# A routed layer on one core: the eight pads of the experts written by one indirect transfer, and the table of tiles computed with one tile per partition

**Trace summary.** The page is one execution under the profiler, slowest core; times in us unless marked ns, Lnnn a source line. Parts: engine busy times, 40 slices in busy tenths (PEclk is TensorE's granted clock), DMA queues, the critical chain, the costliest instruction groups (busy, mean ns, idle before and its releaser), DMA issues.

```text
span 416.8 us, 13745 instructions
## 1 busy us (share of the span) xinstructions
PE 314.3 (75%) x3993; PEld 255.5 (61%) x3994; DVE 273.1 (66%) x1084; ACT 220.2 (53%) x656; POOL 220.8 (53%) x367
## 2 busy tenths in 40 slices
PE   1689987877878877878752079999999999999300
PEld 1356655545545545555441079999999998999300
DVE  4758987787787887876467425555555555555286
ACT  2478866665576566665430135555555555555131
POOL 2413366756656656656667105555555554555352
PEclk9999999999999999999995569999999999999755
DMA  7933321212212110000001212222222222221196
GB/s 204 304 113 108 114 90 65 78 40 77 76 43 80 61 57 29 21 28 29 25 29 47 71 44 64 64 64 63 63 64 65 63 67 56 61 60 56 55 355 197
DMA packets 40157, 33.85 MB, mean 81 GB/s; under 512 B 4998, under 2 KB 32936, under 8 KB 40112
## 3 DMA queue, kind: packets, MB, share of 16 engines
q1 hardware_dynamic: 35216, 24.58, 20.2%
q0 software_dynamic: 4320, 8.43, 6.3%
q10 hardware_dynamic: 576, 0.26, 0.3%
HBM read 17.95 MB, written 15.77 MB: 81 GB/s over the span
## 4 chain that ended last, share of the span: by engine, by line
PE 39%; issue 26%; ACT 13%; DVE 5%; DMA 4%; SPq 2%; another core or an unknown queue 1%; DVEq 1%; POOL 0%; ACTq 0%; POOLq 0%
PE main_scores L704 15%; PE main_scores L690 15%; ACT qT L520 5%; ACT probs L527 5%; PE max_scores L681 2%; DVE x_all L913 2%; DVE x_all L917 2%; PE main_scores L623 1%; DMA choice_rows<-y_s,dest 1%; PE mixed L598 1%; ACT oS L532 1%; DMA yc<-choice_rows 1%; ACT xn2T L512 1%; DMA expert_rows<-pad 1%
## 5 line engine op out<-in xcount | busy, mean ns | idle before, releaser
L474 POOL DMA_INDIRECT choice_rows<-y_s,dest x71 | 78.8, 1109 | 81.6 <-DVE y_s L894 46.5
L545 ACT ACTIVATE hT<-main_scores,ex_cur 128x128 f32<-128x128 f32 x284 | 81.2, 369 | 70.5 <-PE main_scores L690 69.7
L772 DVE TENSOR_REDUCE negmax<-max_scores 128x8 bf16<-128x1024 f32 x64 | 77.9, 1217 | 32.6 <-remote 21.7
L527 ACT ACTIVATE probs<-main_scores 128x1024 f32<-128x1024 f32 x64 | 62.0, 1021 | 45.7 <-issue 43.2
L690 PE MATMUL main_scores<-xtT,ex_cur 128*128 128x128 f32 x568 | 78.5, 282 | 1.5 <-DVE xtT L886 1.5
L704 PE MATMUL main_scores<-w_sb,hT 128*128 x568 | 79.2, 283 | 0.4 <-ACT hT L545 0.4
L431 POOL DMA_INDIRECT expert_rows<-xrow,slot_i x64 | 64.2, 1003 | 16.8 <-issue 16.1
L690 PEld LDWEIGHTS main_scores<-xtT,ex_cur 128*128 128x128 f32 x568 | 70.6, 195 | 3.3 <-DVE xtT L886 1.9
L704 PEld LDWEIGHTS main_scores<-w_sb,hT 128*128 128x128 f32 x568 | 69.6, 193 | 1.7 <-issue 0.6
L884 DVE COPY ex_cur<-ex_sb 128x644 f32 x71 | 35.3, 497 | 49.4 <-issue 35.4
L458 POOL TENSOR_TENSOR rstd<-ve,neg_half 128x1 f32<-128x1 f32 x32 | 17.7, 554 | 53.2 <-DVE ve L757 52.9
(11 more groups left out here) (132 smaller groups left out, 473.2 us busy)
## 6 DMA issues: line engine op xcount, KB each, us to landing
xt<-expert_rows SPq DMA_DIRECT2D x71, 64.5 KB
choice_rows<-zeros SPq DMA_DIRECT2D x16, 256.0 KB
yc<-choice_rows SPq DMA_DIRECT2D x16, 256.0 KB, 5.4
ex_sb<-in_L_ffn_W_dram SPq DMA_DIRECT2D x4, 512.0 KB, 4.7
w_sb<-in_L_ffn_W_dram SPq DMA_DIRECT2D x4, 512.0 KB, 4.4
out_dram<-x_all SPq DMA_DIRECT2D x8, 256.0 KB, 3.8
x_all<-in_x_dram SPq DMA_DIRECT2D x5, 384.0 KB, 6.2
ctx_all<-in_ctx_dram SPq DMA_DIRECT2D x5, 384.0 KB, 6.2
```

The costliest lines, as they stand in the source:

```text
L474: nc.gpsimd.indirect_dma_start(y_dram, bass.IndirectOffsetOnAxis(ap=dest[:, v, :], axis=0), y_s[:, v, :], None, bounds_check=last_row, oob ...
L527: nc.scalar.activation(probs[:, b % 2, 2 * g:2 * g + 2, :].rearrange("p g k -> p (g k)"), E_ALL[:, 1024 * g:1024 * g + 1024], ACT.Exp, sca ...
L545: last = nc.scalar.activation(hT[:, v % 2, c, :], H_BANK[v % 2][:, c * P:c * P + P], ACT.Gelu, bias=ex_cur[:, v, FF + D + c:FF + D + c + 1])
L772: V.tensor_reduce(negmax[:, m % 3, 2 * h:2 * h + 2, 0:J], S_ALL[:, :].rearrange("p (g j k) -> p g j k", g=2, j=J), AX.X, ALU.max, negate=T ...
```

**Starting point.**

- median of 3 runs: 418.43 us (417.49 to 420.23)
- the profiled execution: 418.9 us, its span 416.8 us
- granted TensorE clock, mean of the span: 0.932
- busy: PE, PEld: 314.3 us (75%), 255.5 us (61%)
- busy: DVE, ACT, POOL: 273.1 us (66%), 220.2 us (53%), 220.8 us (53%)

**Task.**

```
x = x + tanh(g_xattn) * attention(ctx, ctx, layernorm(x), w_out, b_out)
xt = layernorm(x).reshape(4096, 128)
gates = softmax(xt @ Wg)                       # 8 experts
idx1, idx2 = best, second best expert of each token
pos1 = place among the first choices of idx1   # cumsum over tokens
pos2 = place among the second choices of idx2, after all its first choices
keep1, keep2 = pos1 < C, pos2 < C
xe[idx1, pos1] += xt * keep1 ;  xe[idx2, pos2] += xt * keep2
ye = gelu(xe @ W1 + b1) @ W2 + b2              # per expert
out = ye[idx1, pos1] * w1 * keep1 + ye[idx2, pos2] * w2 * keep2
x = x + tanh(g_ffn) * out
```

**Change tried.** Five things change.

1. The 8 pads are one indirect transfer issued by GpSimd behind its last routed rows. `pad` holds 8 pad rows on each of 128 partitions (4128 bytes each); 16 partitions serve one expert, and `pad_slot` is the word of `expert_rows` at which a partition's 8 rows begin. For a full expert the pads go to a spare place behind the buffer instead of behind its run, so that nothing has to wait for the routed rows before the pads are written. SyncE waits for rows, spare block and pads before it loads the first tile.
2. `write_pads` is gone from SyncE's and ScalarE's queues.
3. The tables are computed on 128 partitions, tile t on partition t, so that each line works on 1 to 16 numbers per partition (one on 128) in place of up to 568 on one partition. Most lines come in pairs that don't depend on each other, of which only the last is waited for.
4. The two columns of the table come back to one partition through two transposes of TensorE and one copy of VectorE (`tab_i`).
5. Constants move: four instructions leave GpSimd's `constants()` in step 0, six are in `pad_constants()` after step 5; VectorE has ten in `table_constants()` at the start of step 7, in place of one in step 2.

The diff, cut (the declarations of the tables' buffers are left out):

```diff
-    xs_dram = nc.dram_tensor("expert_rows", [PAD_ROW + P, ROW], F32, kind="Internal").ap()
+    xs_dram = nc.dram_tensor("expert_rows", [PAD_ROW + P + E * P, ROW], F32, kind="Internal").ap()
-        pad = sb("pad", [P, ROW])
+        pad = sb("pad", [P, PR, ROW])
-        def write_pads(eng, experts):
-            eng.wait_ge(pad_tab_done, 1)
-            ends = [eng.value_load(pad_tab[0:1, e:e + 1], min_val=0, max_val=PAD_ROW) for e in experts]
-            for u in range(NX):
-                eng.wait_ge(row_out[u], 32 * (B // NX))
-            for r in ends:
-                eng.dma_start(xs_dram[bass.ds(r, P), :], pad[:, :]).then_inc(pads_out, 16)
...
-            sp.dma_start(xs_dram[PAD_ROW:PAD_ROW + P, :], pad[:, :]).then_inc(pads_out, 16)
-            write_pads(sp, range(0, E, 2))
+            sp.wait_ge(pad_set, 1)
+            sp.dma_start(xs_dram[PAD_ROW:PAD_ROW + P, :].rearrange("(p r) d -> p (r d)", r=PR),
+                         pad[0:P // PR, :, :].rearrange("p r d -> p (r d)")).then_inc(spare_pad_out, 16)
             sp.wait_ge(table_done, 1)
-            first_rows = [... for v in range(4)]
-            sp.wait_ge(pads_out, 16 * (E + 1))
-            for v in range(4):
+            first_rows = [... for v in range(2)]
+            for u in range(NX):
+                sp.wait_ge(row_out[u], 32 * (B // NX))
+            sp.wait_ge(spare_pad_out, 16)
+            sp.wait_ge(pads_out, 16)
+            for v in range(2):
                 sp.dma_start(xt[:, v, :], xs_dram[bass.ds(first_rows[v], P), :]).then_inc(xt_loaded[v], 16)
+            for v in range(2, 4):
+                r = sp.value_load(row_tab[0:1, v:v + 1], min_val=0, max_val=PAD_ROW)
+                sp.dma_start(xt[:, v, :], xs_dram[bass.ds(r, P), :]).then_inc(xt_loaded[v], 16)
...
+            pool.wait_ge(pad_tab_done, 1)
+            nc.gpsimd.indirect_dma_start(xs_dram.rearrange("r (d one) -> (r d) one", one=1), bass.IndirectOffsetOnAxis(ap=pad_slot[:, 0:1], axis=0),
+                                         pad[:, :, :].rearrange("p r d -> p (r d)"), None).then_inc(pads_out, 16)
...
-            write_pads(act, range(1, E, 2))
             act.wait_ge(gexp_ready, 1)
...
+            pe.wait_ge(tab_ready, 1)
+            for c in range(2):
+                last = nc.tensor.transpose(M0[0:1, c * P:c * P + P], tab[:, c:c + 1], ident[:, :])
+            last.then_inc(tab_psum, 1)
             pe.wait_ge(table_done, 1)
...
+            V.tensor_tensor(row_end[:, :], last_first, first_max[:, :], ALU.min)
+            link(V.tensor_tensor(kept[:, :], last_first, last_second, ALU.subtract))
+            V.tensor_scalar(n_kept[:, :], kept[:, :], -1.0, float(CAP), ALU.add, ALU.min)
+            link(V.tensor_scalar(nt_i[:, :], kept[:, :], float(P - 2), float(CAP + P - 1), ALU.add, ALU.min))
...
+            V.tensor_scalar(pad_slot[:, :], pad_sum[:, :], part_f[:, 2:3], float(ROW), ALU.add, ALU.mult).then_inc(pad_tab_done, 1)
...
+            V.tensor_scalar(tab[:, 1:2], tile_r2[:, :], left[:, 0:1], float(PAD_ROW), ALU.mult, ALU.add).then_inc(tab_ready, 1)
+            dve.wait_ge(tab_psum, 1)
+            V.tensor_copy(tab_i[:, :], M0[0:1, 0:2 * P]).then_inc(table_done, 1)
```

More of the change, by code:

```diff
@@ L57, in flamingo_layer @@
     ROW = D + 1
+    PR = P * E // P
+    assert P % PR == 0 and E * (P // PR) == P
     NZ = K * T // (4 * P)
@@ L182, in flamingo_layer @@
-        row_tab = sb("row_tab", [1, NT], I32)
-        pad_tab = sb("pad_tab", [1, E], I32)
+        kept = sb("kept", [P, E])
+        n_kept = sb("n_kept", [P, E])
+        nt_i = sb("nt_i", [P, E], I32)
+        nt_sh = sb("nt_sh", [P, E], I32)
+        nt_f = sb("nt_f", [P, E])
+        pair_i = sb("pair_i", [P, E, E], I32)
+        earlier = sb("earlier", [P, 2, E, E])
+        t_mul = sb("t_mul", [P, 2, E, E])
+        t_edge = sb("t_edge", [P, 2, E])
+        first_max = sb("first_max", [P, E])
@@ new lines, in flamingo_layer @@
+        row_end = sb("row_end", [P, E])
+        spare = sb("spare", [P, E])
+        full = sb("full", [P, E])
+        to_spare = sb("to_spare", [P, E])
+        moved = sb("moved", [P, E])
+        pad_end = sb("pad_end", [P, E])
+        part_i = sb("part_i", [P, 1], I32)
+        part_e = sb("part_e", [P, 1], I32)
+        part_low = sb("part_low", [P, 1], I32)
+        part_f = sb("part_f", [P, 3])
+        expert_f = sb("expert_f", [P, E])
+        pad_mine = sb("pad_mine", [P, E])
+        pad_sel = sb("pad_sel", [P, E])
@@ new lines, in flamingo_layer @@
+        pad_sum = sb("pad_sum", [P, 1])
+        pad_slot = sb("pad_slot", [P, 1], U32)
+        r_start = sb("r_start", [P, E])
+        r_off = sb("r_off", [P, E])
+        r_step = sb("r_step", [P, E])
+        tile_base = sb("tile_base", [P, 1])
+        past = sb("past", [P, E])
+        past_step = sb("past_step", [P, E])
+        left = sb("left", [P, 1])
+        tile_r = sb("tile_r", [P, 1])
+        tile_r2 = sb("tile_r2", [P, 1])
+        tab = sb("tab", [P, 2])
+        tab_i = sb("tab_i", [1, 2 * P], I32)
@@ L185, in flamingo_layer @@
+        expert_tab, row_tab = tab_i[:, 0:NT], tab_i[:, P:P + NT]
         xt = sb("xt", [P, 4, ROW])
@@ L230, in flamingo_layer @@
         pad_tab_done = sem("pad_tab_done")
+        pad_set, spare_pad_out = sem("pad_set"), sem("spare_pad_out")
+        tab_ready, tab_psum = sem("tab_ready"), sem("tab_psum")
         table_done, pads_out = sem("table_done"), sem("pads_out")
@@ L423, in constants, with pad_constants @@
                 nc.gpsimd.memset(zeros[:, :], 0.0).then_inc(pool_const, 1)
+            def pad_constants():
+                nc.gpsimd.iota(pair_i[:, :, :], [[-1, E], [1, E]], base=0, channel_multiplier=0)
+                nc.gpsimd.iota(part_i[:, :], [[0, 1]], base=0, channel_multiplier=1)
+                nc.gpsimd.iota(expert_f[:, :], [[1, E]], base=0, channel_multiplier=0, allow_small_or_imprecise_dtypes=True)
+                nc.gpsimd.iota(spare[:, :], [[P, E]], base=PAD_ROW + P, channel_multiplier=0, allow_small_or_imprecise_dtypes=True)
+                nc.gpsimd.iota(pad[:, :, D:D + 1].bitcast(I32), [[1, PR], [0, 1]], base=K * T, channel_multiplier=PR)
+                nc.gpsimd.memset(pad[:, :, 0:D], 0.0).then_inc(pad_set, 1)
             def step(t, n, x, a, m, b, p, q, c, w, r, k, d):
@@ L763, in step @@
                     scale_weights()
+                if t == PREP_AT + 7:
+                    table_constants()
                 def maximum(h):
@@ L874, in _ @@
-            V.tensor_scalar(row_tab[:, :], tile_r4[:, :], float(PAD_ROW), None, ALU.add).then_inc(table_done, 1)
+            V.tensor_tensor(r_start[:, :], row_end[:, :], n_kept[:, :], ALU.subtract)
+            link(V.tensor_tensor(t_mul[:, :, :, :].rearrange("p a b c -> p (a b) c"), earlier[:, :, :, :].rearrange("p a b c -> p (a b) c"),
+                                 nt_f[:, :].unsqueeze(1).to_broadcast([P, 2 * E, E]), ALU.mult))
+            V.tensor_tensor(moved[:, :], to_spare[:, :], full[:, :], ALU.mult)
@@ new lines, in _ @@
+            link(V.tensor_reduce(t_edge[:, :, :], t_mul[:, :, :, :], AX.X, ALU.add))
+            V.tensor_tensor(pad_end[:, :], row_end[:, :], moved[:, :], ALU.add)
+            V.tensor_scalar(past[:, :], t_edge[:, 1, :], part_f[:, 0:1], None, ALU.is_le)
+            link(V.scalar_tensor_tensor(out=r_off[:, :], in0=t_edge[:, 0, :], scalar=float(-P), in1=r_start[:, :], op0=ALU.mult, op1=ALU.add))
+            V.tensor_tensor(pad_sel[:, :], pad_end[:, :], pad_mine[:, :], ALU.mult)
+            link(V.tensor_tensor(r_step[:, 0:E - 1], r_off[:, 1:E], r_off[:, 0:E - 1], ALU.subtract))
```

81 lines of the change are left out of this document (25 added, 56 removed).

**Outcome.** New time over old: 0.9883, so faster.

| | before | changed |
|---|---|---|
| median | 419.33 us (417.49 to 420.49, 4 runs) | 414.11 us (413.83 to 414.96, 4 runs) |
| profiled execution, its span | 418.9, 416.8 us | 414.96, 413.1 us |
| granted TensorE clock, mean of the span | 0.932 | 0.932 |

The ratio is 0.9883, 95% interval 0.9839 to 0.9927: 1.2% faster, just on the fast side of what the measurement can tell from no change. The two profiled executions differ by 3.9 us, the medians by 5.2.

The account below looks back on a forecast made before the run. The pads' landing was taken to set the start of the experts. From the profiled 418.9 us, 3.2 for the pads off and 0.6 for attention on gave 416.3; the median 0.5 below, 415.8 us, range 413.3 to 419.2.

Parts of the forecast that it names:

- within 1%: Whole kernel: a time between 414.2 and 422.6 us, which the measurement can't tell from no change; chance 0.78.
- What bounds the kernel now: Between attention and experts: the pads' landing sets the start of the experts, the table does not.
- The pads: Ahead of the first tile: one transfer behind the last routed rows lands at 236.4 us, gain 3.2 us (2.3 to 4.1).
- Descriptors cost by size: Rival, GpSimd's pads transfer: pieces of 4128 bytes cut into eight need 7.7 us; kernel at 420.3 us; chance 0.08.
- The table: Behind routing: ready at 231.2 us, SyncE's two reads over by 232.1; off the path, its 2.4 us gain worth nothing.
- GpSimd's constants: Behind step 5: six instructions, 1.5 us; copy of `values` about 1 us later, `rstd` not moved; cost 0, bound 0.3.
- VectorE's constants: Start of step 7 in attention: ten instructions take 1.1 us, TensorE slips 0.6 us; bounds 0 and 1.1.
- "quick" rival: Pads and attention: landing at 235.1 us, gain 4.5 us, attention's delay absorbed at cost 0; 413.9 us; chance 0.15.

Follow-up runs that it names:

- e1: The changed kernel with the pads again as eight DMAs that wait for the routed rows, so the new table alone; ratio to before 1.000, 418.77 us.
- e2: The changed kernel with the table of tiles again on one partition and no transposes, so the new pads alone; ratio to before 0.9922, 415.57 us.
- e3: The changed kernel with VectorE's ten constant instructions at step 33, in the pipeline's drain, in place of step 7; ratio to before 0.989, 414.34 us.
- e8: The changed kernel with VectorE's table_constants() called five times, in steps 7, 11, 15, 19 and 23; ratio to before 1.0061, 420.11 us.
- e12: The changed kernel with table_constants() called five times, in steps 7, 25, 27, 29 and 31; ratio to before 1.0041, 420.59 us.
- e4: The changed kernel with a second transfer of the same pads to another DRAM buffer, SyncE waiting for both; ratio to before 0.9963, 417.09 us.
- e6: The changed kernel with the pads' transfer ahead of GpSimd's very last routed transfer; ratio to before 0.991, 414.4 us.
- e5: The changed kernel with pads as eight DMAs from SyncE and ScalarE, without waiting for the routed rows; ratio to before 0.9986, 417.57 us.

**Why the prediction was right, and where its sizes were off.**

The forecast was 415.8 us within 413.3 to 419.2; measured 414.11. The likeliest case was "within 1%", and the ratio of 1.2% lies just beyond, on the side to which the text gave 0.17. The mechanism is the one that was forecast, but the size was not: the forecast's gain is 2.6 us, the profiles show 3.9 and the medians 5.2. That the time itself came out no more than 1.7 us from the forecast is luck in part: the forecast started from a median of 418.43 us for the kernel before, which is 419.33 with its fourth run, and this error of the base took 0.9 us off that of the gain.

**What bounds the kernel now** held. e1 takes the table's gain alone and wins nothing; what is won is in the pads, to which e2 adds at most 0.6 us for the table.

**The pads**: "what is won is the wait for the rows ahead of them and the serial issue of four DMAs per queue". Both are shown in kind, the wait with 1.4 to 2.2 us and the whole form of the transfer, of which the serial issue is a part, with 2.1 to 2.9. The prediction didn't size them apart; the form turned out the larger, and a serial read of row numbers goes with it. The sum's term was mis-sized: landing 4.63 us after the start (bounds 3.7 and 5.4), measured 3.79. The data moved at 400 GB/s; I had taken 257 and 330 from the routed rows' bursts, the one a burst's bytes over the width of its slice, and so a lower bound, the other a mean over the time of all the packets. In slices of 0.1 us the last routed burst reads up to 372 GB/s, with pieces of 516 bytes. Start and landing took 2.4 us, where 2.1 had stood as the fixed part and up to 1.3 more for a slow landing. The gain is 3.9 us in place of 3.2. "Descriptors cost by size" falls by GpSimd's 0.96 us (0.95 to 1.31 over all the profiles).

**The table** is off the path, as said, with cover that was less wide than forecast: ready at 232.7 in place of 231.2, 0.7 of that from the later routing, the rest in lines of 0.41 and 0.34 us and a wait of 0.41 before `tab`. SyncE's two reads behind it took 2.5 us (232.7 to 235.2) where the forecast has 0.9; that term was wrong and cost nothing, since 1.1 us of cover were left.

**GpSimd's constants**: the copy of `values` starts at 34.02 (before 33.08), 0.94 us later where "about 1 us" was forecast; the prediction's 34.9 is a slip of addition, 33.08 and 1 make 34.1. `rstd` starts at 35.73, not moved. Cost 0, as forecast.

**VectorE's constants**: the local mechanism came as written: 1.1 us, TensorE 0.65 us late with a wait of 0.45 us for the maximum. But the 0.6 us in the sum are wrong: attention makes them good, as the "quick" rival had it; e3's 26th sequence is no sooner without them, and e8's and e12's four further calls cost 0.1 us each. The end of routing is 0.73 us later, which looks like the forecast and isn't it. Of that, 0.30 lie in attention. All eleven profiles with one call of the constants, e3's too, have 0.3 to 0.5 us there against the one profile of before; what makes them (GpSimd's constants among other things) is not shown. The other 0.39 lie in the drain, from the 29th sequence's reciprocal to the last, and go with the granted clock. Where it stays at 1.00 from 200 to 215 us that stretch takes 12.93 us (before), 12.96 (e4), 12.96 (e6) and 12.99 (e12); e8, where it falls at 213 us, has 13.86. In the nine others it falls to 0.50 for some 3 us between 205 and 211 us: 13.32 in the changed kernel, 13.67 in e1, and 14.43 to 14.69 in the rest. The stretch from 207 to 210 us before and then in the changed kernel:

```profile
207.00:210.00 3.00, 1.90 (x42) 1.59 (x42) 1.42 (x11) 2.15 (x3) 1.73 (x6) 1.00 0.15 47
```

```profile
207.00:210.00 3.00, 3.00 (x50) 2.66 (x46) 0.72 (x5) 2.05 (x2) 1.89 (x5) 0.50 0.18 52
```

TensorE had been at the full 2.4 GHz level until then in both (granted 1.00 from 200 to 205) and hardly differently busy (3.69 and 3.62 of those 5 us); in one execution it falls to 1.2 GHz in the middle of the drain, and is then busy all the time. Why it falls in one and not in the other is open.

**Profile and median.** By the profiled executions the pieces close: -3.9 pads, +0.7 end of routing, -0.5 in the loop (142.65 to 142.17 us), -0.2 outside the span, together -3.9 from 418.9 to 414.96. The forecast's own sum was -2.6. That the medians differ by 5.2 comes from where the two profiles lie among their kernel's runs: before's 0.4 below its median, the changed one's 0.9 above. The fall of the clock in the drain goes with 0.4 to 1.8 us and may be a part of the reason: the five profiled executions without it lie 0.1 to 1.1 us below their kernel's median, the nine with it from 0.5 below to 1.3 above, 0.4 above in the mean. No run shows more than that, so this part is argued.

**What to carry to other kernels.**

A stage that begins when scattered data has landed is best read as a chain from the last producer's start: each wait, register read and queue in it is worth its own time, and here eight DMAs with their row numbers read one by one cost more than the wait that stood beside them. A gain in something covered (the table) is worth nothing until the cover shrinks, and then it is needed, here for 0.1 to 0.6 us; so try both halves of a change alone, and see in the trace which of two things that end together would have ended last by itself. Put a small delay into a pipeline whose engines wait for each other in turns at nothing rather than at its length, but look at the whole program: with forty more instructions far ahead of it, the loop here was slower.

**What the runs showed that was not expected.**

- Forty more small instructions on VectorE in attention made the loop over tiles, with the same code, some 4 to 6 us longer (146.4 and 147.0 against 140.6 to 142.7 us), in both placements tried, with the extra time at fixed places of the loop's body.
- One indirect transfer of 4128-byte pieces from SBUF to DRAM ran at some 400 GB/s; eight DMAs with pieces of 516 bytes at 230 to 240, while a routed burst with pieces of that same length read up to 372 in a slice of 0.1 us, so the length alone doesn't set it. GpSimd's time for its 128 descriptors was 0.96 us for either length of piece in most profiles (1.31 for the pads in e2).
- The landing came 0.9 us behind the last data after 0.53 MB, and 1.6 us behind it after two such transfers (one profile each). From start to landing the single transfer took 3.6 to 4.2 us over the profiles.
- A read of one number into SyncE's registers takes 0.27 us at a quiet moment, while in e5 SyncE's queue goes in steps of 0.71 us, at reads and at register arithmetic alike (231.8 to 234.7), while ScalarE's reads up to 232.7 take 0.27 to 0.32 us behind the first.
- In nine of fourteen profiled executions TensorE's granted clock drops to its 1.2 GHz level for some 3 us in the drain of the pipeline, and the drain then takes 13.3 to 14.7 us; in the four where it stays at the full level to 215 us it takes 12.9 to 13.0.
